# Turnings of h and of the gated values through DRAM and VectorE, in a vision tower with linear attention

### What is the reference?

```python
h = patches @ W.T + b + pos                              # L0_tok
# attention on x = layernorm(h), 16 heads of 16
q, k = relu(x @ Wq.T) / 4, relu(x @ Wk.T) / 4
v, u = x @ Wv.T, silu(x @ Wu.T)
kv = einsum('bhlk,bhlv->bhkv', k, v)
out = srms_norm(einsum('bhlk,bhkv->bhlv', q, kv)) * u    # the gated values g
h = h + out @ Wo.T
# FFN on x2 = layernorm(h)
input_acts = gelu(x2 @ input_patterns.T)                 # 2048 patterns
h = h + routed_output(input_acts.mean(axis=1))           # top-k, softmax, top-k: one vector per image
```

### What was edited?

The gated values and h go through DRAM too. h leaves the embedding transposed; VectorE turns it in 32 x 32 blocks into h_runs (ht), SyncE's queue stores these and loads them back with tokens on partitions, and the moments are made from that (hm). The gated values are stored, loaded in runs, turned by VectorE (gt) and split (gs). On SyncE's queue the order for a pair is: pixels of two channels, the gated values' store and loads, the next pair's h, pixels of the third channel, the h2 store, x2's store and loads. h has two buffers; Wo's results stand in other PSUM banks; q waits until the residual sum has read them. Five FFN tiles (before: two) go over to the pair after, f0 begins behind the patch embedding, and f10 alone stands between Wo and the next pair's kvu0. The first pair's h and the last pair's gated values are still turned by TensorE.

```diff
-        LATE = 2
+        LATE = 5
         ORDER = order(
-            "kvu0 kvu1 q xt F14 kvu2 o0 kvu3 xs F15 kvu4 o1 kvu5 f0 kv o2 keep f1 f2 heads tok f3 b0 f4 b1 f5 turn_g "
-            "f6 b2 f7 wo b3 f8 norm turn_h f9 b4 f10 b5 f11 f12 f13")
+            "kvu0 l3 kvu1 l4 q F11 l5 kvu2 o0 kvu3 F12 kvu4 o1 kvu5 F13 kv F14 F15 xt xs heads keep tok ht f0 b0 f1 f2 "
+            "b1 f3 f4 b2 o2 f5 f6 f7 gt gs f8 f9 hm wo f10 norm")
...
+            def store_runs_of_h(p, j):
+                sp.wait_ge(h_blocks, 2 * p)
+                for g in range(GROUPS):
+                    sp.dma_start(by_feature_group(h_dram, j)[g],
+                                 h_runs[g * BLOCK:g * BLOCK + s.run]).then_inc(h_stored, 16)
+
+            def load_h(p, j):
+                sp.wait_ge(h_stored, 16 * GROUPS * p)
+                sp.dma_start(h[:, j], by_tile(h_dram, j)).then_inc(h_in, 16)
...
+            def serve_pair(i, j, pixels=True):
+                p = 2 * i + j
+                if pixels:
+                    load(2 * i + j + 4, j, range(CHANS - 1))
...
+                if not is_last:
+                    store_work(p, j, g_made, g_dram, g_stored)
+                    load_runs(p, j, g_stored, g_dram, g_in)
+                    store_runs_of_h(p + 1, (j + 1) % 2)
+                    load_h(p + 1, (j + 1) % 2)
+                if pixels:
+                    load(2 * i + j + 4, j, range(CHANS - 1, CHANS))
+                store(i, j)
+                if not is_last:
+                    store_work(p, j, x2_made, x2_dram, x2_stored)
+                    load_runs(p, j, x2_stored, x2_dram, x2_in)
...
             def turn_g(i, j, _):
                 p = 2 * i + j
 
-                is_last = isinstance(p, int) and p == s.pairs - 1
-                turn_tokens(p, g_made, g_turned, TOK, None if is_last else h_t_made, whole_columns)
+                if isinstance(p, int) and p == LAST:
+                    turn_tokens(p, g_made, g_turned, TOK)
...
-            def copy_h(i, j):
-                p = 2 * i + j
-                since(act, h2_made, 2 * p)
...
+            def runs_of_h(i, j):
+                p = 2 * i + j
+                if isinstance(p, int) and p == 1:
+                    dve.wait_ge(tail_cleared, 1)
+                since(dve, h_stored, 16 * GROUPS * (p - 1))
+                for m in range(s.halves):
+                    dve.wait_ge(h_t_made, 2 * p + m + 1)
+                    dve.transpose(h_runs[:, :, m::2], windows(h_t[:, m])).then_inc(h_blocks, 1)
...
             def residual(i, j, _):
                 p = 2 * i + j
                 since(dve, h2_stored[j], 16 * 2 * PAIR * i)
-                since(dve, moments_made, 2 * p + 1)
+                dve.wait_ge(moments_made[0], p + 1 if isinstance(p, int) and p == LAST else p + 2)
```

More of the change, by code:

```diff
@@ L154, in tower @@
         patch = [sb(f"patch_{n}", [P, s.ksubs, T2], F32R) for n in ("hi", "lo")]
-        h_t = sb("h_t", [P, s.halves, T2])
+        h_t = sb("h_t", [P, s.halves, T2 + BLOCK - s.run])
+        h_runs = sb("h_runs", [P, s.blocks, s.halves * BLOCK])
         h_ts = [sb(f"h_t_{n}", [P, s.halves, T2], F32R) for n in ("hi", "lo")]
-        h = sb("h", [T, PAIR, 2, D])
+        h = sb("h", [T, 2, PAIR, 2, D])
         h2 = sb("h2", [T, 2, PAIR, 2, D])
@@ L168, in tower @@
         turning = pat_nat[:].rearrange("p t d -> p (t d)")
-        x2_runs = turning[:, 0:TURN_WORDS].rearrange("p (t f) -> p t f", t=s.blocks)
-        x2_t = turning[:, TURN_WORDS:2 * TURN_WORDS].rearrange("p (h t j) -> p h t j", h=s.halves, t=s.blocks)
+        runs = turning[:, 0:TURN_WORDS].rearrange("p (t f) -> p t f", t=s.blocks)
+        turned_runs = turning[:, TURN_WORDS:2 * TURN_WORDS].rearrange("p (h t j) -> p h t j", h=s.halves, t=s.blocks)
         bias_nat = sb("bias_nat", [P, 2, s.halves])
@@ L210, in tower @@
                 at = 0 if m == 4 else m * D
-                groups.append(("mat", [mat_nat[:, m, e, d * P:(d + 1) * P] for e in range(s.halves)],
+                groups.append(("mat", [half_columns(mat_nat[:, m, e], d) for e in range(s.halves)],
                                [t[:, d, at:at + D] for t in dst]))
@@ L230, in tower @@
         pixels_turned, newton_step, scale_made = sem("pixels_turned"), sem("newton_step"), sem("scale_made")
-        patch_low, h_low, stats_made, moments_made = sem("patch_low"), sem("h_low"), sem("stats_made"), sem("moments_made")
+        patch_low, h_low = sem("patch_low"), sem("h_low")
+        stats_made = [sem(f"stats{n}_made") for n in range(2)]
+        moments_made = [sem(f"moments{n}_made") for n in range(2)]
         gate_made, kv_masked, head_sq_made = sem("gate_made"), sem("kv_masked"), sem("head_sq_made")
@@ L253, in flat, with windows @@
             return ap.rearrange("p t d -> p (t d)")
-        def whole_columns(ap, d):
-            return ap[:, d * P:(d + 1) * P]
+        def windows(ap):
+            step, words = ap.ap
+            return bass.AP(ap.tensor, ap.offset, [step, (s.run, s.blocks), (1, BLOCK)])
         def by_run(ap):
@@ L279, in order @@
                     for step in text.split()]
-        LATE = 2
+        LATE = 5
         ORDER = order(
-            "kvu0 kvu1 q xt F14 kvu2 o0 kvu3 xs F15 kvu4 o1 kvu5 f0 kv o2 keep f1 f2 heads tok f3 b0 f4 b1 f5 turn_g "
-            "f6 b2 f7 wo b3 f8 norm turn_h f9 b4 f10 b5 f11 f12 f13")
+            "kvu0 l3 kvu1 l4 q F11 l5 kvu2 o0 kvu3 F12 kvu4 o1 kvu5 F13 kv F14 F15 xt xs heads keep tok ht f0 b0 f1 f2 "
+            "b1 f3 f4 b2 o2 f5 f6 f7 gt gs f8 f9 hm wo f10 norm")
         FIRST = order(
-            "O0 kvu0 O1 kvu1 O2 q B0 B1 p0 B2 kvu2 B3 B4 kvu3 B5 p1 kvu4 o0 kvu5 p2 kv o1 o2 p3 heads tok p4 b0 b1 "
-            "p5 turn_g b2 wo b3 p6 norm turn_h p7 b4 b5")
+            "O0 kvu0 O1 kvu1 O2 q B0 B1 p0 B2 kvu2 B3 B4 kvu3 B5 p1 kvu4 o0 kvu5 p2 kv o1 o2 p3 heads tok ht p4 b0 b1 "
+            "p5 b2 gt gs p6 hm p7 wo norm")
         FINAL = order(
[L289 to L292, removed]
+            "kvu0 kvu1 q F11 kvu2 kvu3 F12 kvu4 kvu5 F13 kv F14 F15 xt xs heads keep f0 f1 f2 f3 f4 f5 turn_g f6 f7 f8 "
+            "wo f9 f10 norm f11 f12 f13 f14 f15 turn_x keep_last")
+        for steps, kinds in ((ORDER, (("f", FFN - LATE), ("o", CHANS), ("b", 3))), (FINAL, (("f", FFN),)),
+                             (FIRST, (("o", CHANS), ("b", 3), ("O", CHANS), ("B", s.ksubs), ("p", 8)))):
             for kind, count in kinds:
@@ L295, in tower @@
         assert [n for what, n in ORDER if what == "F"] == list(range(FFN - LATE, FFN))
+        assert [n for what, n in ORDER if what == "l"] == list(range(3, s.ksubs))
         LAST = s.pairs - 1
@@ L316, in run_pair @@
                     continue
+                if what == "l":
+                    if "b" in steps:
+                        steps["b"](2 * i + j + 1, (j + 1) % 2, n)
+                    continue
                 if what not in steps:
@@ L325, in run_pair @@
                     steps[what](2 * i + j - 1)
+                elif what in ("gt", "gs"):
+                    steps[what](2 * i + j)
                 elif what in "ob":
@@ L328, in run_pair @@
                         steps[what](2 * i + j + 2, j, n)
-                elif what in ("tok", "turn_h"):
+                elif what in ("tok", "ht", "hm"):
                     if j == 0:
@@ L367, in _, with load @@
         def _(sp):
-            def load(p, j):
-                for c in range(CHANS):
+            def load(p, j, chans=range(CHANS)):
+                for c in chans:
                     sp.wait_ge(pixels_turned, CHANS * (p - 2) + c + 1)
@@ L382, in store, with by_feature_group, by_tile @@
                                      h2[:, j, n, t]).then_inc(h2_stored[j], 16)
-            def turn_x(i, j):
+            def by_feature_group(dram, j):
+                return dram[j].rearrange("(t r) (g f) -> g r t f", r=s.run, g=GROUPS)
+            def by_tile(dram, j):
+                return dram[j].rearrange("(i t p) d -> p i t d", i=PAIR, t=2)
+            def store_runs_of_h(p, j):
[3 more added lines that the diff above has]
+                                 h_runs[g * BLOCK:g * BLOCK + s.run]).then_inc(h_stored, 16)
@@ new lines, in load_h, with store_work, load_runs @@
+            def load_h(p, j):
+                sp.wait_ge(h_stored, 16 * GROUPS * p)
+                sp.dma_start(h[:, j], by_tile(h_dram, j)).then_inc(h_in, 16)
+            def store_work(p, j, made, dram, stored):
+                sp.wait_ge(made, 2 * p + 2)
+                sp.dma_start(by_tile(dram, j), work).then_inc(stored, 16)
+            def load_runs(p, j, stored, dram, landed):
+                sp.wait_ge(stored, 16 * (p + 1))
+                for g in range(GROUPS):
+                    sp.dma_start(runs[g * BLOCK:g * BLOCK + s.run], by_feature_group(dram, j)[g]).then_inc(landed, 16)
@@ L391, in turn_x @@
-                runs = x2_dram[j].rearrange("(t r) (g f) -> g r t f", r=s.run, g=GROUPS)
-                for g in range(GROUPS):
```

(130 more changed lines are left out.)

61 lines of the change are left out of this document (29 added, 32 removed).

### Where does the old version spend its time?

How to read it: one execution, slowest core, us unless ns; L and a number is a source line. 1 busy time by engine, 2 the same in 40 slices (tenths; PEclk the granted TensorE clock), 3 DMA queues, 4 the chain that set the end, 5 groups by cost and what they waited for, 6 DMA issues and landing times. The chain is left out here.

```text
span 1580.9 us, 34287 instructions
## 1 busy us (share of the span) xinstructions
PE 1491.3 (94%) x10882; PEld 1399.4 (89%) x10882; DVE 979.9 (62%) x2510; ACT 921.7 (58%) x3299; POOL 121.5 (8%) x246
## 2 busy tenths in 40 slices
PE   7799999999999999999999999999999999885881
PEld 6699999999999999999999999999999999873780
DVE  6766666665666666666666666666666654375776
ACT  4466666666666666666666666666666656672330
POOL 2000000000000000000000000000000000000000
PEclk9899999999999999999999999999999999998995
DMA  9422222222222222222222222222221111159007
GB/s 211 103 67 64 60 63 55 60 63 65 65 65 65 65 65 60 60 59 61 60 60 64 65 65 61 59 62 56 60 63 30 30 32 32 64 191 352 38 2 325
DMA packets 116177, 124.42 MB, mean 79 GB/s; under 512 B 67498, under 2 KB 98594, under 8 KB 115106
## 3 DMA queue, kind: packets, MB, share of 16 engines
q1 hardware_dynamic: 115202, 123.12, 26.9%
q10 hardware_dynamic: 928, 0.69, 0.2%
HBM read 85.61 MB, written 38.13 MB: 78 GB/s over the span
## 5 line engine op out<-in xcount | busy, mean ns | idle before, releaser
L737 ACT ACTIVATE ffn<-ffn 128x196 f32<-128x196 f32 x1024 | 327.8, 320 | 206.9 <-PE ffn L607 206.8
L607 PE MATMUL ffn<-x_t_hi,pat_w_hi 128*128 128x392 f32 x1024 | 358.2, 350 | 1.4 <-DVE x_t_lo L892 1.4
L607 PE MATMUL ffn<-x_t_hi,pat_w_lo 128*128 128x392 f32 x1024 | 348.4, 340 | 0.0
L607 PE MATMUL ffn<-x_t_lo,pat_w_hi 128*128 128x392 f32 x1024 | 348.2, 340 | 0.0
L607 PEld LDWEIGHTS ffn<-x_t_hi,pat_w_hi 128*128 128x128 f32 x1024 | 192.3, 188 | 5.5 <-DVE x_t_lo L892 1.5
L607 PEld LDWEIGHTS ffn<-x_t_lo,pat_w_hi 128*128 128x128 f32 x1024 | 193.0, 188 | 1.2
L737 ACT ACTIVATION_READ_ACCUMULATOR ffn<-ffn 128x1 f32 x1024 | 192.8, 188 | 0.0
L607 PEld LDWEIGHTS ffn<-x_t_hi,pat_w_lo 128*128 128x128 f32 x1024 | 192.4, 188 | 0.0
L535 PE MATMUL gen<-qkvu_w_hi,h_t_hi 128*98 128x512 f32 (+1 forms) x512 | 173.5, 339 | 5.2 <-ACT q_t L686 5.0
L535 PE MATMUL gen<-qkvu_w_hi,h_t_lo 128*98 128x512 f32 (+1 forms) x512 | 172.9, 338 | 0.0
L535 PE MATMUL gen<-qkvu_w_lo,h_t_hi 128*98 128x512 f32 (+1 forms) x512 | 172.7, 337 | 0.0
(11 more groups left out here) (222 smaller groups left out, 2853.2 us busy)
## 6 DMA issues: line engine op xcount, KB each, us to landing
raw<-in_x_dram SPq DMA_DIRECT2D x752, 56.0 KB, 2.0
h_dram<-h SPq DMA_DIRECT2D x128, 98.0 KB
x_dram<-shared SPq DMA_DIRECT2D x31, 392.0 KB
pat_nat<-x_dram SPq DMA_DIRECT2D x124, 98.0 KB
process_nat<-ocess_input_weights_dram SPq DMA_DIRECT2D x8, 1024.0 KB, 4.8
process_t<-h_dram SPq DMA_DIRECT2D x8, 896.0 KB, 10.6
out_dram<-process_t SPq DMA_DIRECT2D x8, 896.0 KB, 5.9
h_early<-h_dram SPq DMA_DIRECT2D x4, 896.0 KB, 12.1
```

Of the source, the lines that this page charges most:

```text
L607: last = pe.matmul(fb[f % FFN_BANKS][:, 0:T2], a[:, d, f * P:(f + 1) * P], b[:, d, :], start=n == 0, stop=n == 3 * s.halves - 1)
L737: last = act.activation(cols, cols, ACT.Gelu, accum_out=gelu_sum[:, par, at:at + 1])
```

### What were the times without the change?

| what | value |
|---|---|
| time, median of 3 runs | 1583.21 us (1582.3 to 1583.65) |
| profiled execution, its own time | 1582.65 us |
| its span | 1580.9 us |
| TensorE busy (products) | 1491.3 us, 94% |
| VectorE busy | 979.9 us, 62% |
| ScalarE busy | 921.7 us, 58% |
| GpSimd busy | 121.5 us, 8% |
| mean busy share of the DMA engines, 100 to 1100 us | 0.23 to 0.24 |
| x2 stores issued (pairs) | 31, from 72.0 to 1319.0 us |
| products of turn_h | 256, mean 273 ns |
| products of turn_g | 264, mean 249 ns |
| VectorE's block transposes of x2 | 62, median 626 ns |

### Did it help?

The kernel now needs 0.54% more time.

The changed kernel takes 1591.12 us, the kernel before 1583.21 us in the same runs (medians of 5): ratio 1.0054, 95% interval 1.0041 to 1.0067. It is slower, by about 8 us. The forecast was 1572 us.

What follows compares the result with a forecast made beforehand. TensorE's queue was taken to bound the steady part: 1583 less 49 for removed turnings, plus 30 for waits before Wo and 8 for the first pairs, gave 1572 us. The range was 1546 to 1602 us, 8 times in 10.

Steps and rivals of the forecast that it cites:

- the removed turnings: On TensorE's queue: eight turnings each of gated values and h leave per pair, saving 1.6 us a pair, about 49 us.
- the wait before Wo: Each pair: gated values' DRAM trip makes 20 us from heads to Wo against 19 us of filling; about 1 us, 30 in all.
- TensorE's queue sets the steady part: Steady part: TensorE has no idle time, a pair takes 41.5 us, only what leaves its queue or makes it wait counts.
- h's trip, behind the gated one on the same queue: Each pair: h's DRAM trip ends near Wo's end and holds the residual sum closely; no size given.
- a way to the other side: Steady part: pixels slow the trips, late h moments hold residual, q, k/v; wait over 1.6 us a pair; slower 0.35.
- the start: First pairs: no FFN tiles to cover the DRAM trips, about 8 us more.

### Why was the prediction wrong?

The main cause of the measured outcome: h's way through DRAM stands behind that of the gated values on SyncE's queue and has pixel loads behind its own load, so the third kvu product of a pair (kvu2) starts 30.3 us behind the first product of the heads, where TensorE's work up to there takes 28.7 us. These 1.6 us are what the removed turnings had saved. Both halves of the cause are shown by runs. With the pixels of the third channel moved away from h's load alone, the kernel fell from 1591.1 to 1572.7 us. With the gated values turned by TensorE again, so that h's trip stood behind no other while the pixels stayed behind h's load, TensorE had no wait in the steady part and the kernel took 1568.1 us. And the wait before Wo is not the cause: with an FFN tile put into it alone, the kernel did not fall at all (1596.1 us).

- What is bound by what: the forecast said that TensorE's queue sets the steady part and that only what leaves it or makes it wait counts. That held. VectorE is busy for 134 us of 200 (before 125) and ScalarE for 123 (before 126), so neither is full; what counts of them is when they make what TensorE waits for.
- The removed turnings were put at 1.6 us a pair, 49 us in all. Measured: 0.71 and 0.91 us, 1.63 us a pair, 50 us in all. (The 1.04 us that the forecast read for the turnings of h is the length of their records; of the queue they take 0.79 us, and 0.91 us with the slow product.)
- The wait before Wo was put at 1 us: 20 us from the heads to Wo against 19 us of work. Measured: 0.93 us, Wo 19.7 us behind the heads. Its parts came out too: the gated values were ready after 9.5 us (8.9 and about 1 us of delay were forecast), the trip took 7.35 us (7.25, as x2's in the trace of before), transposes, rounding and residue 2.9 us (2.8).
- **The step that failed** is a term left out of the sum: the forecast said that h's trip, behind the gated one on the same queue, "ends near Wo's end and holds the residual sum closely", and gave it no price. Its end was placed about right, for the moments began 22.9 us behind the heads and Wo, of 2.9 us, ended at 22.6. But what hangs on the moments is not only the residual sum: GpSimd's scales, ScalarE's k and v, and q_t behind them in ScalarE's order. That chain ends in a wait of 0.70 us before kvu2, 0.76 us with what q and the first kvu products lose, some 20 us in all. Without that wait the kernel takes 1572.7 us (the third channel's loads moved). That this meets the forecast of 1572 us to 1 us is in part luck: the other terms missed by 1 to 2 us each, to both sides.
- The forecast also named a way to the other side: pixels sharing the queue and the DMA engines, late moments holding q and k/v, a wait of over 1.6 us a pair, 1600 us at 2 us. This is what happened; the sum of the waits was 1.7 us. Its figures do not fit the forecast's own terms, though: a wait of 2 us gives 1583 - 49 + 62 + 8 = 1604 us, and with the 8 us of the start the change loses from 1.3 us a pair on. What made it come true is the pixel loads right behind h's load: with them moved, the wait before kvu2 was 0.02 us. The trace of before has no such case, as the pixel loads stand 9 us behind x2's there.
- The waits were added up as if each had its own price. They are nested: filling Wo's wait with an FFN tile brought nothing on the changed kernel, and 9.3 us (1572.7 to 1563.4) once h's load was free of the pixels.
- The start was put at 8 us above the regular wait before Wo. From the first pair's heads to the fourth's TensorE stood idle for 9.2 us more than before (17.9 against 8.6). The first pair's Wo waits 8 us more (11.2 against 3.2), and the next pairs have waits of their own; but of another wait of the second pair, 5.0 us for q_t before the change, only 1.0 us is left. Some 3 us of the 9.2 are the regular wait of these three pairs, and behind the last pair's heads 1.2 us more are idle. So the term was sized about right.

### What carries over to other kernels?

When work is taken off the bounding engine and sent through DRAM, follow every transfer to the last instruction that hangs on it, through the orders of all the engines, and compare that time with the bounding engine's work between the same two points. In these runs the largest excess was the price, and the waits ahead of it were part of it, not added to it. Two trips in a row on one queue are one long trip for the second: here the second started 2.8 us sooner when the first was taken away, and the wait was gone. Put transfers that nobody waits for behind those that somebody does wait for, even where they are issued later anyway: eight pixel loads issued behind h's load delayed it by 1.0 us on average.

### What did the runs show of the hardware?

A load was slowed by loads issued after it on the same queue. h's load took 4.5 us from issue to the first reader with eight pixel loads issued from 0.6 us behind it (4.05 to 5.01 over 24 pairs), and 3.5 us (3.20 to 3.76) without them, at the same DMA share of 0.41. The Trainium skill, "DMA: Bandwidth & Descriptors", section "Two DMAs through the same engine are not ordered", says that within one queue of one DMA engine descriptors start in order but are pipelined, so that a later one may complete while an earlier one's write is not finished. The packet records of the traces fit that: the first packets of pixels (3.5 KB each) begin some 1.8 us behind the issue of h's load, and on average 35 of them before its last packet is through. But the records do not tell the engines apart, so an overlap within one engine is not shown.

Only a part of the 1.0 us lies in the data. h's 392 packets of 1 KB are through 3.25 us behind the issue with the pixel loads behind them, and 2.97 us without (means of the same 24 pairs). The other 0.7 us lie between the last packet and the first reader, which starts 1.25 us behind it with the pixels, and 0.55 us without. VectorE stood idle in that time and waited for the load, so what came late is the signal that the load is done; why it did, no run here shows.

Turnings on TensorE whose source columns are taken with a step of two (every other feature) have weight loads of 216 ns (median, with only h sent through DRAM); with columns side by side, as in the kernel before, the median was 141 ns. Eight turnings took 0.87 us of the queue in place of 0.62 us. I had not expected the step of the columns to show in the weight load. The trace of the kernel before holds both cases under one line: of the 264 turnings listed there for the gated values, eight are the last pair's x2, turned by the same function from the same buffer with a step of two. Their weight loads took 198 to 218 ns, those of the last gated values just before them 138 to 142 ns, at the same granted clock:

```profile
1341.14 0.70 PEld L573 LDWEIGHTS gen<-ident,shared 98*128 98x128 f32 x8 [0.96 <-DVE shared L884]
...
1353.23 1.04 PEld L573 LDWEIGHTS gen<-ident,shared 98*128 98x128 f32 x8
```

With only h sent through DRAM this makes the turnings 0.26 us a pair dearer than was expected.
